# Two thirds of an expert unit per batch in the third attention stage, and batch norm, layer norm and router of the last stage by blocks of five tiles

**Profile.** One profiled execution on the slowest core, in us unless ns is written; L12 is line 12 of the kernel. 1 busy time (PEld: TensorE's weight loads), 2 busy tenths in 40 slices (PEclk: granted clock), 3 DMA queues, 4 the chain that ended last, 5 costly groups with the idle time before them and its releaser, 6 DMA issues.

```text
span 3260.0 us, 43277 instructions
## 1 busy us (share of the span) xinstructions
PE 2241.1 (69%) x11313; PEld 1661.5 (51%) x11314; DVE 1933.9 (59%) x5138; ACT 948.9 (29%) x2484; POOL 1627.2 (50%) x1674
## 2 busy tenths in 40 slices
PE   3776267777765677777558888899777777773443
PEld 1365245555553455555446766677655555552333
DVE  6645577777773445555734444545877777768533
ACT  0330121122223555555524434422411222210122
POOL 0003377777715777777147677000467777730033
PEclk8887587887877888888758889999888788876567
DMA  3211344444414444444032121120444444420245
GB/s 108 87 44 56 77 131 130 127 133 130 129 31 136 133 132 132 133 131 132 22 94 52 38 50 46 42 75 1 124 116 132 130 129 132 129 67 0 53 136 163
DMA packets 162511, 313.13 MB, mean 96 GB/s; under 512 B 36758, under 2 KB 104009, under 8 KB 162147
## 3 DMA queue, kind: packets, MB, share of 16 engines
q0 software_dynamic: 75360, 188.47, 21.5%
q1 hardware_dynamic: 87044, 123.35, 12.3%
HBM read 272.71 MB, written 38.99 MB: 96 GB/s over the span
## 4 chain that ended last, share of the span: by engine, by line
PE 39%; DVE 23%; POOL 13%; issue 12%; DMA 5%; ACT 4%; DVEq 2%; SPq 1%; POOLq 0%; ACTq 0%
PE PS L2146 15%; POOL arena L697 12%; PE PS L2053 5%; PE PS L2065 4%; DVE arena L1093 4%; DMA arena<-tab,idx 3%; PE PS L1956 3%; PE PS L2022 3%; DVE arena L1114 2%; DVE MA L749 1%; PE PS L2043 1%; DVE MX L749 1%; DVE MB L749 1%; PE PS L2250 1%; SPq L444 1%
## 5 line engine op out<-in xcount | busy, mean ns | idle before, releaser
L697 POOL DMA_INDIRECT arena<-tab,idx x1608 | 1564.8, 973 | 1323.4 <-issue 774.2
L2146 PE MATMUL PS<-arena,oneh 128*128 128x272 f32 (+1 forms) x3216 | 990.3, 465 | 173.3 <-DVE arena L1093 82.9
L2146 PEld LDWEIGHTS PS<-arena,oneh 128*128 128x128 f32 x3216 | 701.5, 240 | 407.7 <-DVE arena L1093 122.9
L1114 DVE TENSOR_TENSOR arena<-arena,PS 128x272 f32 (+1 forms) x804 | 315.5, 392 | 219.3 <-PE PS L2146 111.1
L1093 DVE TENSOR_TENSOR arena<-arena,PS 128x512 f32<-128x512 f32 (+1 forms) x584 | 296.5, 560 | 33.2 <-DVE MX L749 4.2
L1628 ACT ACTIVATE oneh<-PS 128x1024 f32<-128x1024 bf16 x204 | 209.0, 1024 | 323.7 <-PE PS L2089 323.7
L749 DVE TENSOR_TENSOR_SCAN MA<-flN,sS 128x128 f32<-128x128 bf16 x102 | 43.5, 426 | 356.5 <-ACT sS L1628 356.5
L2053 PE MATMUL PS<-arena 128*128 128x320 f32 x640 | 221.3, 481 | 14.6 <-ACT arena L1645 14.6
L1956 PE MATMUL PS<-ident,arena 128*128 128x128 f32 (+2 forms) x447 | 83.9, 340 | 206.4 <-DVEq L746 62.7
L2065 PE MATMUL PS<-arena 128*128 128x256 f32 x800 | 190.7, 382 | 0.9 <-DVE arena L1202 0.6
L1709 ACT ACTIVATE arena<-arena 128x256 f32<-128x256 f32 x440 | 185.8, 495 | 0.0
(11 more groups left out here) (356 smaller groups left out, 3032.6 us busy)
## 6 DMA issues: line engine op xcount, KB each, us to landing
onehT<-rel_rows_m SPq DMA_DIRECT2D x84, 512.0 KB, 4.0
arena<-tab,idx POOLq DMA_INDIRECT x1608
tab<-arena SPq DMA_DIRECT2D x15, 660.0 KB, 3.4
onehT<-rel_rows_f SPq DMA_DIRECT2D x18, 512.0 KB, 4.3
xs<-arena SPq DMA_DIRECT2D x1, 7168.0 KB, 38.6
arena<-xs SPq DMA_DIRECT2D x14, 512.0 KB, 4.1
ys<-arena SPq DMA_DIRECT2D x14, 512.0 KB, 3.0
y_units<-arena SPq DMA_DIRECT2D x10, 640.0 KB, 5.6
```

The source lines that it names most:

```text
L697: pool.indirect_dma_start(out=R[:, j, u, 0:c + 8], out_offset=None, in_=tab[g], in_offset=bass.IndirectOffsetOnAxis(ap=idx[:, j, u:u + 1], ...
L1114: tt(a, a, b, ALU.add).then_inc(S("step_done"), 1)
L2146: ins = mm(to, oneh[:, u // G, u % G, :], R[:, j, u, 0:c + 16], start=(u % 2 == 0), stop=(u % 2 == 1))
```

**Old kernel.**

| | before |
|---|---|
| median of three runs | 3257.55 us (3256.27 to 3258.9) |
| time of the profiled execution | 3261.78 us |
| its span | 3260.0 us |
| PE, PEld busy | 2241.1 us (69%), 1661.5 us (51%) |
| DVE busy | 1933.9 us (59%) |
| ACT busy | 948.9 us (29%) |
| POOL busy | 1627.2 us (50%) |
| chain of waits, by engine | PE 39%, DVE 23%, POOL 13%, issue 12%, DMA 5%, ACT 4% |
| mean granted TensorE clock | 0.81 |

**Task.**

```python
xn = layernorm(x)
x = x + gat_gat(xn) + linear_attention(xn)          # layer 0, two graph attentions
x = x + ffn0(layernorm(x))                          # router: a third graph attention over 2,048 nodes, 32,768 edges
                                                    # scores, top 2 of 4, weights
                                                    # sum of gate[e] * (gelu(x @ W1[e] + b1[e]) @ W2[e] + b2[e])
xn = layernorm(x)
out = gat(xn) + bias                                # layer 1, fourth graph attention
out = (out - mean(out, 0)) * rsqrt(var(out, 0) + eps) * gamma + beta
x = x + (out + xn) + mix(xn)
xn = layernorm(x)
idx = argmax(xn @ router_w.T + router_b)            # top 1 of 32 experts
x = x + relu(relu(xn @ W1[idx] + b1[idx]) @ W2[idx] + b2[idx])
```

**Patch.** Twelve units lie in the loop instead of nine. Their 156 products stand in one order, in which products up of one unit alternate with products down of the unit before, and are spread evenly over 18 batches of 13 places, so that a batch has two thirds of a unit; VectorE and ScalarE have the same order. Thirteen units wait in DRAM instead of ten, and eight follow the loop, so that the statistics of the next layer norm stand nearer to its end. In the last stage the attention's bias goes into the mean that is subtracted, beta is added to the residual in the last batches of the fourth attention's loop, ScalarE squares, and ScalarE instead of VectorE normalizes. After the scale of the batch norm each block of five tiles goes through scaling, sum, statistics, normalizing, turning and routing by itself, with its own semaphores. The weights of the router and the experts' first bias are loaded before the batch norm ends. Some semaphores are merged under one name.

```diff
@@ -310,7 +310,29 @@
 
 
         UNITS = EXP0 * (T // TB)
-        LOOP, EARLY = 9, 10
+        LOOP, EARLY = 12, 13
+
+        ORDER, PLACES = "uduuduuduudud", 13
+        PRODUCTS = 13 * LOOP
+
+        def product_at(i):
+
+            if i < 8:
+                return "u", 0, i
+            u, r = divmod(i - 8, 13)
+            if u == LOOP - 1:
+                return "d", u, r
+            return ORDER[r], u + (ORDER[r] == "u"), ORDER[:r].count(ORDER[r])
+
+        def place_of(i):
+            return divmod(i * FFN.batches * PLACES // PRODUCTS, PLACES)
+
+        def products(n, places):
+            return [product_at(i) for i in range(PRODUCTS) if place_of(i)[0] == n and place_of(i)[1] in places]
+
+        def batch_of(u):
+            return place_of(8 + 13 * u + (12 if u < LOOP - 1 else 4))[0]
+
 
         def up_bank(u, m):
             return bank(2 if u < LOOP else (2, 4)[m % 2])
@@ -621,6 +645,11 @@
                     row(2, "L1_gnn_bias", "ld_b")
                     row(0, "L1_gnn_gamma", "ld_b2")
                     row(1, "L1_gnn_beta", "ld_b2")
+            sp.wait_ge(S("bn_in"), 1)
+            load(b1r, A["L1_ffn_b1"], "ld_rw")
+            load(rwr, A["L1_ffn_router_w"], "ld_rw")
+            sp.wait_ge(S("bn_done"), 1)
+            row(0, "L1_ffn_router_b", "ld_rb")
             sp.wait_ge(S("fin_done"), 4)
             for k in range(2):
                 load(W1x[:, k, :].rearrange("p (e f) -> p e f", e=EXP1),
@@ -628,10 +657,6 @@
             load(W2x[0:64, :].rearrange("f (e c) -> f e c", e=EXP1), A["L1_ffn_W2"].rearrange("e f c -> f e c"), "ld_moe1")
             sp.wait_ge(S("w2_zero"), 1)
             load(W2x[64:65, :], A["L1_ffn_b2"].rearrange("e c -> (e c)").unsqueeze(0), "ld_moe1")
-            load(b1r, A["L1_ffn_b1"], "ld_moe1")
-            load(rwr, A["L1_ffn_router_w"], "ld_moe1")
-            sp.wait_ge(S("bn_done"), 1)
-            row(0, "L1_ffn_router_b", "ld_rb")
 
             xv = xs_dram.rearrange("(m k p) c -> m p k c", k=SB, p=P)
             yv = ys_dram.rearrange("(m k p) c -> m p k c", k=SB, p=P)
@@ -1115,8 +1140,10 @@
 
                 def y_of(n, k):
 
-                    if g == 2 and n % 2:
-                        y_sum(n // 2, k)
+                    if g == 2:
+                        for kind, u, i in products(n, ((0, 1), (2, 3), (4, 5, 6), (7, 8), (9, 10, 11, 12))[k]):
+                            if kind == "d":
+                                y_sum(u, i)
 
                 def period(q, j, count, more):
 
@@ -1189,6 +1216,8 @@
                     L.loop(whole, per, turn)
                 for n in range(whole * NB, es.batches):
                     period(n // NB, n % NB, S2 if n < es.batches - 1 else es.last, min(2, es.batches - 1 - n))
+                    if beta:
+                        beta(n - es.batches + T // TB)
                 v.wait_ge(S("step_done"), es.steps + (sb_ + 4))
 
             def y_sum(u, k):
@@ -1259,7 +1288,7 @@
                     L.all([tt(a_[:, q, :, :], a_[:, q, :, :], by(n3[1]), ALU.mult),
                            tt(h_[:, q, :, :], h_[:, q, :, :], by(n3[2]), ALU.mult)])
                     L(tt(A_[:, q, 0:c], A_[:, q, 0:c], H[:, q, 0:c], ALU.add))
-                    if g:
+                    if g == 2:
                         L(tt(A_[:, q, 0:c], A_[:, q, 0:c], brow[:, 2, 0:c].unsqueeze(1).to_broadcast((P, n, c)), ALU.add))
                     if told:
                         tell(told)
@@ -1424,9 +1453,9 @@
                 y_direct(u, k)
                 if n % 2 and n // 2 < EARLY:
                     y_add(n // 2)
-                if n == last - 8:
+                if n == last - 4:
                     x_stats(*range(T // TB - 1))
-                if n == last - 4:
+                if n == last - 2:
                     score_weights(3, *GATS[3])
                 if n == last - 1:
                     x_rstd(1, slice(0, T - TB))
@@ -1495,48 +1524,72 @@
                 w = slice(4 * q, min(4 * q + 4, T))
                 x = X[:, w, a * P:(a + 1) * P]
                 if not i:
-                    v.wait_ge(S("hstd_ready"), 2)
+                    v.wait_ge(S("x_std"), 4)
                 v.wait_ge(S("bank_full"), BASE["mix1o"][0] + i - 4)
                 tt(x, x, bank(i % 4)[:, 0:(w.stop - w.start) * P].rearrange("p (t c) -> p t c", c=P), ALU.add
                    ).then_inc(S("bank_free"), 1)
-            edges(3, *GATS[3], weights_mixed, mix_add)
-            v.wait_ge(S("bank_free"), BASE["mix1o"][0] + 2 * MIXG)
+
+            row5 = lambda x: x.unsqueeze(1).to_broadcast((P, TB, C))
+
+            def add_beta(b):
+
+                blocks = (0, 1) if b == 1 else (b,)
+                if b == 1:
+                    v.wait_ge(S("ld_b2"), 48)
+                    v.wait_ge(S("bank_free"), BASE["mix1o"][0] + 2 * MIXG)
+                for k in blocks:
+                    x = X[:, k * TB:(k + 1) * TB, :]
+                    L(tt(x, x, row5(brow[:, 1, :]), ALU.add))
+            edges(3, *GATS[3], weights_mixed, mix_add, add_beta)
             finish(3, *GATS[3], told="bn_in")
 
-            bc = lambda q: brow[:, q, :].unsqueeze(1).to_broadcast((P, T, C))
             out3 = Av(C)[:, :, 0:C]
             meanS, varS = R2[:, 0:C], R2[:, C:2 * C]
             base, _ = BASE["bnm"]
             v.wait_ge(S("bank_full"), base - 4)
             ts(meanS, bank(0)[:, 0:C], 1.0 / N, None, ALU.mult).then_inc(S("bank_free"), 1)
             v.wait_ge(S("bank_free"), base + 1)
-            L(tt(out3, out3, meanS.unsqueeze(1).to_broadcast((P, T, C)), ALU.subtract))
+            v.wait_ge(S("ld_b"), 80)
+            L(tt(meanS, meanS, brow[:, 2, :], ALU.add))
+            L(tt(meanS, brow[:, 2, :], meanS, ALU.subtract))
             for b in range(T // TB):
                 q = slice(b * TB, (b + 1) * TB)
-                L(tt(nodes(R4)[:, q, :], out3[:, q, :], out3[:, q, :], ALU.mult))
-                tell("bn_in")
+                L(tt(out3[:, q, :], out3[:, q, :], row5(meanS), ALU.add))
+                tell("bn_diff")
             v.wait_ge(S("bank_full"), base - 3)
             ts(varS, bank(0)[:, 0:C], 1.0 / N, None, ALU.mult).then_inc(S("bank_free"), 1)
             v.wait_ge(S("bank_free"), base + 2)
             tell("bn_var")
             v.wait_ge(S("bn_std"), 1)
             L(v.reciprocal(varS, varS))
-            v.wait_ge(S("ld_b2"), 48)
             L(tt(varS, varS, brow[:, 0, :], ALU.mult))
-            L(tt(out3, out3, varS.unsqueeze(1).to_broadcast((P, T, C)), ALU.mult))
-            L(tt(out3, out3, bc(1), ALU.add))
-            L(tt(X[:, :, :], X[:, :, :], out3, ALU.add))
+            tell("bn_done")
+            shift = rowsum[:, 64:64 + T]
+
+            def rest_rows(b):
+
+                q = slice(b * TB, (b + 1) * TB)
+                v.wait_ge(S("std_block"), T // TB + b + 1)
+                L(v.reciprocal(rstd[:, q], rstd[:, q]))
+                L(stt(out=shift[:, q], in0=mv[:, q, 0], scalar=-1.0, in1=rstd[:, q], op0=ALU.mult, op1=ALU.mult))
+                tell("xn_ready")
+            for b in range(T // TB):
+                q = slice(b * TB, (b + 1) * TB)
+                L(tt(out3[:, q, :], out3[:, q, :], row5(varS), ALU.mult))
+                L(tt(X[:, q, :], X[:, q, :], out3[:, q, :], ALU.add))
+                block_stats(b)
+                tell("var_block")
+                if b:
+                    rest_rows(b - 1)
             tell("fin_done")
-            tell("bn_done")
-
-
-            norm_stats()
-            norm(1, nodes(R1))
+            rest_rows(T // TB - 1)
+
             v.wait_ge(S("ld_rb"), 16)
-            base, _ = BASE["rt"]
-            v.wait_ge(S("xt_used"), 1)
-            consume(v, "rt", lambda t, k: tt(lg[:, bass.ds(t, 1), :].rearrange("p a e -> p (a e)"), bank(k)[:, 0:32],
-                                             brow[:, 0, 0:32], ALU.add))
+            for b in range(T // TB):
+                v.wait_ge(S("rt_ps"), b + 1)
+                L(tt(lg[:, b * TB:(b + 1) * TB, :], bank(5 + b % 3)[:, 0:TB * EXP1].rearrange("p (t e) -> p t e", e=EXP1),
+                     brow[:, 0, 0:EXP1].unsqueeze(1).to_broadcast((P, TB, EXP1)), ALU.add))
+                tell("rt_read")
             mx = rowsum[:, 0:T]
             L(v.tensor_reduce(mx, lg, AX, ALU.max))
             L(tt(eq, lg, mx.unsqueeze(2).to_broadcast((P, T, 32)), ALU.is_equal))
@@ -1711,9 +1764,11 @@
 
                 def gelu_of(n, *ms):
 
-                    if g == 2 and n % 2 == 0:
+                    if g == 2:
                         for m in ms:
-                            gelu(n // 2, m)
+                            for kind, u, i in products(n, ((0, 1), (2, 3), (4,), (5, 6), (7, 8), (9,), (10, 11), (12,))[m]):
+                                if kind == "u":
+                                    gelu(u, i)
 
                 def period(q, j, more, ahead):
 
@@ -1768,6 +1823,7 @@
                     period(n // NB, n % NB, U if n < es.batches - 2 else 2 * es.last,
```

(171 more changed lines are left out.)

**Effect.** The kernel now needs 2.4% less time.

| | before | after |
|---|---|---|
| median | 3256.91 us (3256.01 to 3258.9, four runs) | 3183.32 us (3178.7 to 3186.91, four runs) |
| ratio | | 0.9764, 95% interval 0.9741 to 0.9787 |
| span of the profiled execution | 3260.0 us | 3185.2 us |
| mean granted TensorE clock | 0.81 | 0.82 |

The change takes 74 us off; 84 us were forecast. Where they went is read by stages. A stage ends at a mark that both traces have: the first expert product, the first instruction of VectorE's closing work behind the third attention, the last direct addition of an expert's rows, the first of the closing work behind the fourth attention, the first instruction behind the router's products.

What follows compares the result with a forecast made beforehand. It took GpSimd's gathers to bound the third attention's loop and TensorE the stretch behind it. From 3257.6 us: 48 off behind the loop, 5 added in it, 41 off in the last stage, giving 3173 us, range 3145 to 3205.

Steps and rivals of the forecast that it cites:

- The stretch behind the third attention's loop: Expert units after that loop: TensorE alone sets the pace, 17 us a unit; three fewer units save 48 us.
- The third attention's loop of 18 batches: Third attention: GpSimd's gathers set the pace; three more units, spread evenly, cost 5 us in all for bubbles.
- GpSimd's wait for indices: Third attention's loop: once per pair GpSimd idles 5.71 us; evenly spread products, 5.7 us more per pair, should fill it.
- the gathers by themselves the limit: Third attention's loop: GpSimd issues a gather every 1.25 us, so 20 us a batch and 40 us a pair.
- The prediction's strongest way to the other side: Loop grows 3 us a batch, 54 us in all; ScalarE eats the last stage's gain; 3265 us; slower given 0.04.
- The last stage: Batch norm to router: blocks overlap, bias, beta and weight wait leave the chain; 46 us less, 41 after beta's cost.
- Up to the scale of the batch norm: Last stage before the scale is known: bias off the chain and earlier squares, forecast to save 10 us.
- handing over the last one: Last stage after the scale: five blocks of about 6 us, plus 9 us for the last block's hand-over, 39 us.
- Beta: Its addition leaves the last stage's chain for the fourth attention's last batches, where 5 us come back.
- The forecast's other end: The slow outcome: loop 54 us longer, last stage's gain eaten by ScalarE, 3265 us; slower given 0.04.

**Why the prediction was right, and by how much its terms were off.**

The main cause of the gain, 74 us: three expert units went from the stretch behind the third attention, in which TensorE alone set the pace (busy for 184 of 187 us), into that attention's loop, in which it had idle time, and the last stage's batch norm, layer norm and router went through in blocks, one behind the other. With the units alone, the last stage as before, the kernel took 3213.59 us against 3255.1 for the kernel before on the same chip, 41.5 us less. The rest, some 30 us, is the last stage, net of what it costs earlier.

**The stretch behind the third attention's loop, with the rest of the expert units, came out as sized, but through two errors that cancel.** The prediction took 17 us a unit and 48 us for three, after 3 us for statistics that fall closer to the end. It measured 47.3 us (195.5 to 148.2). The two halves can be told apart: with nine units in the loop and the new place of the statistics the stretch took 201.7 us, so three units are worth 53.5 us, not 51, and the later statistics cost 6.2 us, not 3. That the sum was met within 1 us is luck. VectorE shows why the statistics cost more: it works 8.9 us in one piece on four blocks while the sums of products wait for it.

```profile
2203.60 0.42 DVE L1246 TENSOR_TENSOR arena<-PS,arena 128x256 f32<-128x256 f32 x1 [0.76 <-PE PS L2147]
2204.06 0.49 DVE L1248 SCALAR_TENSOR_TENSOR X<-arena,gates,X 128x256 f32<-128x256 f32 x1
2204.58 1.73 DVE L950 BATCH_NORM_STATS2 st<-X 128x6 f32<-128x256 f32 x5
...
2213.68 0.42 DVE L1246 TENSOR_TENSOR arena<-PS,arena 128x256 f32<-128x256 f32 x1
```

This is VectorE's timeline after: between two takings of an expert's rows pass 10 us (2203.60 to 2213.68). From there to the last addition at 2230.3 us VectorE waits for no other engine: it has fallen behind, and TensorE waits for it (1.7 us before the product at 2219.63).

**The third attention's loop of 18 batches was to grow by 5 us and grew by 6.3 (389.0 to 395.3), but one reason given did not hold.** The prediction said that products spread evenly would fill GpSimd's wait for indices, which it took at 5.71 us in each pair of batches. That was the longest such wait: between 1703 and 2057 us they were 21.6 us in all, some 2.6 us a pair. At twelve units they fell to 6.4 us, and 8.8 us for TensorE's sums came in. But evenness alone gives nothing that shows: with nine units, spread evenly, the loop took 387.1 us, with nine in the old order 389.0. So the growth was hit partly by luck. What made three more units cheap is what TensorE did with its time. Before, it waited up to 4.5 us for a batch's scores and then worked at the lower clock: the product up shortly after such a wait took 2.50 us, ten microseconds earlier, at the full clock, 1.34 us (PE's timeline before):

```profile
1828.13 1.34 PE L2053 MATMUL PS<-arena 128*128 128x320 f32 x4
...
1835.11 0.33 PE L1956 MATMUL PS<-ident,sE 128*128 128x128 f32 x1 [2.93 <-ACT sE L1628]
...
1837.67 2.50 PE L2053 MATMUL PS<-arena 128*128 128x320 f32 x4
```

The granted clock was 1.00 from 1823.0 to 1831.0 us and 0.50 from 1836.7 to 1843.0 us; between them TensorE was busy for 1.51 of 5.7 us. The Trainium skill, page "TensorE: Matmul & The Clock Gate", section "HAM oscillation — how this bites in real kernels", tells of a kernel in which TensorE waits for data longer than its bursts of matmuls last, and each burst starts again at the lower clock; the two products of 1.34 and 2.50 us around this wait agree. With three units more these waits are rare (6.1 us in all instead of 31.1) and the mean granted clock in the loop is 0.96 instead of 0.87, so 52 us of work cost 28.5 us of busy time, and 22 us of idle time went: 6.3 us net. No run changed the clock alone; its part is read from the busy times.

Nor were the gathers by themselves the limit at nine units, as the prediction had it. With three units the loop took 362.3 us, and there GpSimd waited for other engines for only 1.2 us; that is the length that the gathers set, with the last batches' steps behind them. From three to twelve units the loop grew by 33 us, 3.7 us a unit on the mean, against 17.8 us behind the loop. That would fit products which lie in TensorE's queue between a batch's small steps, but the runs do not part this from the clock. So the units belong into the loop up to twelve at least; whether a thirteenth would cost more wasn't tried.

**The prediction's strongest way to the other side was real for another order of the products, and the even order avoided it.** It named products landing on the chain between a batch's small steps, 54 us in all. With the same twelve units in lumps, a whole unit's products in each of two batches of three, the loop took 444.5 us instead of 395.3, 49 us more, and the kernel 3235.65 us: nearly all that the three units gain behind the loop was paid back in it. GpSimd waited 64.4 us for TensorE's sums (8.8 in the even order, both between 1703 and 2057 us), and TensorE, at a mean clock of 0.86 instead of 0.96, was busy 35.0 us longer with the same products.

**The last stage was mis-sized: 36.4 us measured, 46 forecast.** Up to the scale of the batch norm the time fell from 65.8 us (2932.75 to 2998.52) to 54.6 (2895.65 to 2950.26), 11.2 us, about as forecast (10). The term that failed is the one behind it. Five blocks of about 6 us were right (5.9 us, 29.2 in all), but 9 us were allowed for handing over the last one, and it took 21.1 us (2979.5 to 3000.6). Two things make up the 12.1 us.

The first, 7.0 us, is TensorE's work, which the prediction took to keep up with VectorE. It does not: its turns and routing take 2.2 and 4.1 us a block, 6.3 us, more than VectorE's 5.9. From 2970 to 3000 us it is busy for 29.53 of 30 us at a clock of 0.50:

```profile
2970.00:3000.00 30.00, 29.53 (x140) 29.51 (x140) 10.26 (x33) 15.55 (x43) 6.92 (x1) 0.50 0.69 129
```

(The stretch in the trace after, its us, busy us and instructions of PE, PEld, DVE, ACT and POOL, then clock, DMA share and GB/s; PE is TensorE's matmuls.) With half of the routing products left out the stretch shortened by 7.0 us and TensorE waited for ScalarE's copies again. The trace before held the price: there the turns took 9.01 us and the routing 19.03 us, together 5.6 us a block, at mean clocks of 0.65 and 0.57, so hardly less than VectorE's block. The turns, in the chain that ended last before:

```profile
3044.41 9.01 PE PS L1956 x51
```

The second, the other 5 us, is the last block's own way through ScalarE and TensorE. With half of the routing 14.0 us still passed behind VectorE's last block: 6.2 us until ScalarE had normalized it, behind the earlier blocks' work in its queue, then its turns and the routing of two blocks. In the changed kernel the first block's routing, too, starts only at 2972.8 us, 22.6 us after VectorE began, as it stands in TensorE's order behind the second block's turns, which begin at 2970.5 us. Whether another order of turns, copies and routing would shorten this wasn't tried.

**Beta was under-priced.** Five us were put down for its five additions of 1.49 us in the last batches of the fourth attention, 7.4 us of VectorE's time. Measured: 8.4 us between the two traces, 8.8 us between the changed kernel's and one without beta, 11 us between the means of the traces with and without. So the additions lie on the chain of those batches for all of their length. That they seem to cost more would fit a delay of other engines' steps too, but traces of one kind differ by 3 us among themselves, so this isn't shown.

Together: loop and units came within 2 us of the forecast, the last stage gave 10 us less and beta cost 3 us more; the first stages happened to be 4.5 us shorter in the profiled execution. The medians, 3183 us measured and 3173 forecast, differ by 10 us. (The forecast's other end, 54 us more loop and no gain in the last stage, adds up to 3264 us; 3265 was written.)

**What to carry to other kernels.**

Work that fills TensorE's waits can cost much less than its length: here 52 us of products cost 28.5 us of busy time and 6.3 us of loop, as the granted clock rose with them. Read its idle time and its clock in that stretch before pricing work by its busy time elsewhere, and spread it finely, since whole lumps gave the gain back here. When a stage is cut into blocks, price every engine's share of a block, at the clock that the trace grants there. The hand-over behind the last block holds that block's way through all the engines' queues (14 us here, with half of the routing) and the backlog of the slowest one (7 us more). Additions moved into a loop are not free when they lie on its chain.

**What was not expected of the hardware.**

TensorE's granted clock was 0.50, the lower of its two levels, in the whole stretch of turns and routing behind the batch norm (2970 to 3000 us after), although its busy time there was 29.53 of 30 us. Ahead of it TensorE had waited 17.5 us for the first block, until 2964.3 us. Twenty matmuls of the routing and their weight loads took 4.1 us. With only three units in the third attention's loop the mean clock there was 0.61, with nine even ones 0.85, with twelve 0.96: from three to twelve, nine units, 156 us of work at the full clock, added 61 us of busy time.
